# Loading the expert tiles' rows from the SyncE queue into eight buffers, in a fused four-layer kernel

### What is the reference?

```python
xf = x.reshape(-1, 512)                                  # 800 tokens
shared = silu(xf @ sw1[0]) @ sw2[0]                      # 512 -> 352 -> 512
scores = sigmoid(xf @ gate_w.T)                          # 16 experts in 4 groups
...                                                      # the two best groups, then the two best experts
combine = zeros((N, 16)).at[arange(N)[:, None], ti].add(tw)
out = shared
for e in range(16):
    out = out + combine[:, e:e + 1] * (silu(xf @ w1[e]) @ w2[e])
```

### Which lines change?

The rows of tile `k` land on the semaphore of the same tile's weights, which now counts four transfers of 16 instead of three. SyncE issues them: the first eight after the scatter, each later one when tile `k - 8` has left its weights' buffers, just ahead of the weights. The row buffers are eight slices of `got`, which is written only after the last tile. GpSimd keeps the scatter, the stores and the gather. `turn(k)` waits for the rows and the weights together.

```diff
-    NXS, NY, NWB = 3, 4, 8
+    NY, NWB = 4, 8
...
-        xs = [sb(f"xs{i}", [128, D]) for i in range(NXS)]
...
         got = sb("got", [128, NT, 2, D])
+        xs = [got[:, i // 2, i % 2, :] for i in range(NWB)]
...
             load(NE, s1, s2, s_in)
-            for k in range(NE + OVER):
+            def rows(k):
+                sp.dma_start(xs[k % NWB], xslot[128 * k:128 * (k + 1), :]).then_inc(w_in[k % NWB], 16)
+
+            for k in range(NWB):
+                load(k, w1_sb[k], w2_sb[k], w_in[k])
+            sp.wait_ge(scattered, 16 * 2 * NT)
+            for k in range(NWB):
+                rows(k)
+            for k in range(NWB, NE + OVER):
                 b = k % NWB
-                if k >= NWB:
-                    sp.wait_ge(o_full, k - NWB + 1)
                 if k == NE:
                     sp.wait_ge(eid_ready, 1)
                 e = k if k < NE else sp.value_load(eid[0:1, k - NE:k - NE + 1], min_val=0, max_val=NE - 1)
+                sp.wait_ge(o_full, k - NWB + 1)
+                rows(k)
                 load(e, w1_sb[b], w2_sb[b], w_in[b])
...
-            pool.wait_ge(scattered, 16 * 2 * NT)
-
-            def fetch(k):
-                if k >= NXS:
-                    pool.wait_ge(t_full, k - NXS + 1)
-                pool.dma_start(xs[k % NXS][:], xslot[128 * k:128 * (k + 1), :]).then_inc(xs_in[k % NXS], 16)
-
-            for k in range(NXS):
-                fetch(k)
             for k in range(NE + OVER):
                 pool.wait_ge(y_ready, k + 1)
                 pool.dma_start(yslot[128 * k:128 * (k + 1), :], y[k % NY][:]).then_inc(y_out[k % NY], 16)
-                if k + NXS < NE + OVER:
-                    fetch(k + NXS)
...
             def turn(k):
-                pe.wait_ge(xs_in[k % NXS], 16 * (k // NXS + 1))
+                pe.wait_ge(w_in[k % NWB], 64 * (k // NWB + 1))
...
             def hidden(k):
                 b = k % NWB
-                pe.wait_ge(w_in[b], 48 * (k // NWB + 1))
                 pe.wait_ge(t_copied, k + 1)
```

More of the change, by code:

```diff
@@ L1665, in layer1_moe @@
         scattered = sem("scattered")
-        xs_in = [sem(f"xs_in{i}") for i in range(NXS)]
         t_full, t_copied = sem("t_full"), sem("t_copied")
@@ L1796, in turn @@
                 for c in range(KC):
-                    mm = nc.tensor.transpose(pX[k % 2][:, c * 128:(c + 1) * 128], xs[k % NXS][:, c * 128:(c + 1) * 128], ident[:])
+                    mm = nc.tensor.transpose(pX[k % 2][:, c * 128:(c + 1) * 128], xs[k % NWB][:, c * 128:(c + 1) * 128], ident[:])
                 mm.then_inc(t_full, 1)
```

### Where does the old version spend its time?

The page is one execution under the profiler, slowest core; times in us unless marked ns, Lnnn a source line. Parts: engine busy times, 40 slices in busy tenths (PEclk is TensorE's granted clock), DMA queues, the critical chain, the costliest instruction groups (busy, mean ns, idle before and its releaser), DMA issues. The chain is left out here.

```text
span 2285.6 us, 32043 instructions
## 1 busy us (share of the span) xinstructions
PE 1815.0 (79%) x11311; PEld 1116.7 (49%) x11311; DVE 1204.6 (53%) x2486; ACT 992.4 (43%) x1933; POOL 153.5 (7%) x202
## 2 busy tenths in 40 slices
PE   5999999999999689994688887978898855454463
PEld 2554555555554474552355555646555534343352
DVE  4646456456464536778688877878885400000002
ACT  1434434334334432442488878878986100000000
POOL 0000000000000000000011111111110210000003
PEclk8999999999999799997699999999999877767676
DMA  8000000000000400110400000000000833433313
GB/s 266 14 4 13 17 4 13 17 0 17 17 0 4 180 1 28 37 31 0 175 2 2 2 2 2 1 2 1 1 1 2 283 120 104 138 104 114 128 37 109
DMA packets 48385, 113.74 MB, mean 50 GB/s; under 512 B 5442, under 2 KB 11502, under 8 KB 48270
## 3 DMA queue, kind: packets, MB, share of 16 engines
q1 hardware_dynamic: 41742, 90.87, 12.1%
q0 software_dynamic: 6528, 21.24, 2.6%
HBM read 90.86 MB, written 21.23 MB: 49 GB/s over the span
## 5 line engine op out<-in xcount | busy, mean ns | idle before, releaser
L1468 DVE TENSOR_REDUCE d_mx<-d_pS 128x1 f32<-128x1024 f32 (+1 forms) x300 | 346.7, 1156 | 74.1 <-PE d_pS L1165 67.2
L1165 PE MATMUL d_pS<-K3T,d_Q3T 96*128 96x512 bf16 (+1 forms) x1152 | 316.6, 387 | 72.9 <-DVE d_mx L1468 34.7
L1354 ACT ACTIVATE d_E<-d_pS,d_nm 128x1024 int16<-128x1024 f32 (+1 forms) x300 | 349.4, 1165 | 1.6 <-PE d_pS L1165 1.5
L1995 DVE COPY e_y<-e_pO 128x512 f32<-128x512 f32 x28 | 19.4, 692 | 404.5 <-PE e_pO L1820 404.5
L1362 ACT COPY d_IT<-d_pT 128x512 f32<-128x512 f32 (+1 forms) x300 | 170.4, 568 | 108.1 <-PE d_pT L1209 100.7
L1209 PEld LDWEIGHTS d_pT<-identb,d_I 128*128 128x128 bf16 x2300 | 160.2, 101 | 78.9 <-issue 20.7
L351 ACT ACTIVATE a_P<-a_pS,a_nm,a_qscale 100x461 f32<-100x461 f32 x128 | 94.2, 737 | 229.3 <-DVE a_nm L458 229.2
L1797 PE MATMUL e_pX<-ident,e_xs 128*128 128x128 f32 x112 | 30.4, 428 | 198.3 <-DMA e_xs<-xslot 198.3
L1209 PE MATMUL d_pT<-identb,d_I 128*128 128x128 bf16 x2300 | 185.8, 225 | 1.6 <-DVE d_I L1485 1.0
L1165 PEld LDWEIGHTS d_pS<-K3T,d_Q3T 96*128 96x128 bf16 x1152 | 86.7, 100 | 185.2 <-DVE d_mx L1468 87.8
L1864 ACT COPY e_xsT<-e_pX 128x512 f32<-128x512 f32 x28 | 16.4, 586 | 296.9 <-PE e_pX L1797 296.9
(11 more groups left out here) (310 smaller groups left out, 2864.5 us busy)
## 6 DMA issues: line engine op xcount, KB each, us to landing
e_w<-in_w SPq DMA_DIRECT2D x28, 704.0 KB, 4.4
e_w<-in_w SPq DMA_DIRECT2D x28, 512.0 KB, 5.9
xslot<-d_zero SPq DMA_DIRECT2D x28, 256.0 KB, 7.6
e_xs<-xslot POOLq DMA_DIRECT2D x28, 256.0 KB, 6.5
yslot<-e_y POOLq DMA_DIRECT2D x28, 256.0 KB, 6.3
a_kr<-in_ctxT SPq DMA_DIRECT2D x8, 722.0 KB, 4.1
scratch<-in_ctxF SPq DMA_DIRECT2D x11, 512.0 KB, 3.8
e_w<-in_w SPq DMA_DIRECT2D x28, 192.0 KB, 6.9
```

Source lines behind the costliest of these rows:

```text
L1165: mm = nc.tensor.matmul(out[:, a:a + n], Q3T[:, i, :], K3T[:, i, key + a:key + a + n], start=True, stop=True)
L1354: nc.scalar.activation(E[:, i % 2, key:key + keys], pE[s][:, 0:keys], ACT.Exp, bias=nm[:, i % 2, 0:1], scale=nm[:, i % 2, 1:2], accum_out= ...
L1468: nc.vector.tensor_reduce(mx[:, first + s:first + s + 1], pM[s][:, 0:PIECE[s][1]], AX, ALU.max)\
```

### How fast was the old version?

| | before |
|---|---|
| median of 3 runs | 2280.33 us (2278.54 to 2281.44) |
| the profiled execution's own time | 2287.31 us |
| its span in the trace | 2285.6 us |
| PE busy over the span | 1815.0 us (79%) |
| mean granted TensorE clock over the span | 0.896 |

### What happened to the run time?

Run time went down by 11.4%.

| | before | after |
|---|---|---|
| median | 2279.43 us (2278.12 to 2281.44) | 2021.00 us (2017.01 to 2023.40) |
| ratio of the two, 95% interval | | 0.8864 (0.8848 to 0.8880) |
| the profiled execution's own time; its span | 2287.31 us; 2285.6 us | 2023.40 us; 2021.6 us |
| PE busy over the span | 1815.0 us (79%) | 1747.7 us (86%) |
| mean granted TensorE clock over the span | 0.896 | 0.942 |

The kernel became 258.4 us faster.

A forecast was written before the change was run, and what follows sets the result against it. The serial path through GpSimd, no engine, bounds the expert loop. 28 tiles at 6.22 us (174) plus 4 for the start and 3 for transfers make 181 instead of 417 us: 2280.3 - 236 = 2044 us, 8 in 10 between 2032 and 2085.

The forecast's parts named there:

- the path and its end: Expert loop: fetch, its issue, VectorE copy and store's issue leave the serial GpSimd path; TensorE's work remains, 6.22 us a tile.
- Hidden (2.66 us) and output (2.58 us): TensorE's hidden and output products in each tile of the expert loop, priced at 2.66 and 2.59 us near full clock.
- a clock that stays low: Expert loop: hidden would remain near 4.6 us and the tile near 8.3 us, some 58 us more.
- transfers held to 113 GB/s: Expert loop: transfers kept at its present rate, 17.4 us a tile, about 2290 us; chance of slower 0.01.
- the size of a turn: Turn of each tile in the expert loop, without a wait and near full clock (0.97): 1.94 / 2 = 0.97 us.
- the start at the lower clock: Start of the expert loop, with TensorE at a lower clock: about 4 us added.
- an allowance for transfers: Expert loop: 3 us added for transfers that must keep up with TensorE, with eight buffers lending some five tiles of slack.
- a slip in the marks: Expert loop: 28 tiles at 6.22 us, each with an output of 2.59 us, 174 us, set against the measured 417.4 us.
- The transfers: Expert loop: 1,920 KB (1.97 MB) a tile at 326 GB/s take 6.0 us, just under TensorE's 6.22.
- A rival that was half right: Rival for the order-alone run: GpSimd's queue was slow, SyncE's is faster; 17 us a tile, about 2279 us; no chance given.

### Why the time fell by 258 us, and why that was more than predicted

**The main cause.** In the kernel before, GpSimd issued the fetch of a tile's rows only behind the store of the tile three earlier, the last that TensorE's program finishes ahead of the turn that needs those rows. Copy (0.70 us), store issue (0.54 us) and fetch (7.1 us) stood in the open, and TensorE sat idle for 194 of the loop's 417 us. (A hidden product and an output of the tiles between, together 5.25 us at full clock, do not need those rows, but stand behind that turn in TensorE's program; another order of TensorE's work was not run.) With the fetch issued three tiles earlier on the same GpSimd queue into the same three buffers, and nothing else changed, the kernel took 2023.25 us: the whole gain of the change (2021.00 us; as parts of the time before, 0.8861 and 0.8864). With the fetch issued one tile earlier it took 2062.23 us. With SyncE, eight buffers and the common semaphore, but the fetch held until the same result as before, it took 2163.47 us.

**Where the 259 us of the loop lie.** TensorE's idle time in it fell from 194 us to none, and its busy time from 223 to 158 us for the same products. The second part is the clock: the granted clock was 0.70, a mean of its two levels 1.2 and 2.4 GHz, behind waits of 4.9 to 8.9 us in each tile, and 1.00 once TensorE no longer stopped. With idle products put into the waits of the kernel before, the clock rose to 1.00, the hidden product fell from about 4.6 to 2.66 us, and the time fell by 62 us. The Trainium skill, page "TensorE: Matmul & The Clock Gate", Part 1, says that a gate halves the clock of a TensorE that has lately been idle; these traces agree, with 0.70 against 1.00.

**The step that held: the path and its end.** I forecast that the fetch, its issue, the copy and the store's issue leave the path and TensorE's own work remains. They did: 5.68 us a tile, with no wait for rows behind the first one. Hidden (2.66 us) and output (2.58 us) came as priced. The two dangers that I named did not come: a clock that stays low (it was 1.00) and transfers held to 113 GB/s (they moved 319 to 332 GB/s).

**The step that failed: the size of a turn.** I priced a turn at 1.94 / 2 = 0.97 us, from the loop's first two, and called that near full clock. The clock that I cited for it, 0.97, was that of the loop's last 9 us, in which no turn stands. The stretches of the kernel before, at the loop's start (us; PE, PEld, DVE, ACT, POOL busy; PE clock; DMA share; GB/s):

```profile
1834.26:1836.20 1.94, 1.94 (x9) 1.65 (x9) 0.00 (x0) 0.59 (x1) 0.00 (x0) 0.50 0.41 133
...
1839.58:1842.68 3.10, 3.10 (x30) 3.10 (x28) 0.00 (x0) 1.02 (x3) 0.00 (x0) 1.00 0.00 0
```

The first two turns ran at a clock of 0.50. The third one lay 4 us later in the same chain of before, at a clock of 1.00:

```profile
1836.20 3.38 PE e_pH L1808 x24
1839.58 0.44 PE e_pX L1797 x4
1840.02 2.66 PE e_pH L1808 x24
```

0.44 us, the time that every turn behind the first two has after the change. The rows that the prediction rested on do not hold this piece; in the chain it fills the gap between 1836.20 + 3.38 and 1840.02.

**The sum again.** The loop was forecast at 181 us and took 158.3. Of the 22.7 us, 28 x (0.97 - 0.44) = 14.8 are the turns; 2.1 the start at the lower clock, put at 4 us and measured at 1.9 (the first two turns and the first hidden product took 1.68 + 3.78 us after the change, against 0.88 + 2.66 at full clock); 3.0 an allowance for transfers that was not needed; and 2.6 a slip in the marks: 28 outputs were counted, while the 417.4 us end with the 27th; the rest is rounding. With the turn alone put right the forecast would have been 2029 us, still 3 us below the range; the allowances and the slip make up the rest. With the start as it was measured after the change, the sum is 28 x 5.68 - 2.6 + 1.9 = 158.3 us, and 2280.3 - 259 = 2021 us.

**The transfers.** I put them at 6.0 us a tile, just under TensorE's 6.22; at the real 5.68 us they are the slower of the two, and the rule "the slower one sets the pace" would have given 6.0. It did not, because only 20 of the 28 tiles load weights in the loop, the load is some five tiles (28 us) ahead, and a lag of 0.3 us a tile would add up to 6 us in 20 tiles. The trace shows the lag: of the transfers issued from 1838 to 1860 us, a tile's rows landed 4.6 us after their issue and the last of its weights 9.4 us (medians); of those issued from 1940 to 1952 us, 8.9 and 13.8 us, which is some 4.3 us more and still well within 28 us. The transfers ran at a share of 0.97 to 1.04 over 120 us and at 319 to 332 GB/s, and no product waited. By that lag I estimate that they would come to bound a longer loop of this kind; that was not run.

**A rival that was half right.** Another reading of the gain is that GpSimd's queue is slow and SyncE's fast. SyncE's queue does make a late fetch shorter, 2.8 us against 7.1, where it goes ahead of the weights and not beside them; on GpSimd's own queue the last five fetches of the kernel before, with no weights beside them, took 3.1 to 3.3 us. In the kernel before, GpSimd issued a store at 2043.29 and a fetch at 2043.82 us, while SyncE loaded weights. What the two queues then moved (packets, MB, share of the transfer engines; q0 is GpSimd's queue, q1 SyncE's), first from 2043.80 to 2047.50, then from 2047.50 to 2050.80 us:

```profile
q1 hardware_dynamic: 281, 1.00, 96.5%
...
q0 software_dynamic: 160, 0.52, 39.9%
q1 hardware_dynamic: 247, 0.44, 35.6%
```

For over 4 us behind the store's issue only weights moved; then both queues moved side by side. With no weights left, at 2179.67 us, GpSimd's queue began 1.1 us behind the store's issue. The Trainium skill, page "DMA: Bandwidth & Descriptors", section "Queues, rings and completion order", says that each DMA engine takes turns between the queues that have work for it; the second stretch agrees with that, the first does not show it. Why GpSimd's queue begins so late beside weights stays open. SyncE's queue is no part of the final gain: issued early on the GpSimd queue, the fetch took 8.0 us and the kernel 2023 us.

### What carries over to other kernels?

Where an engine issues a load behind a store in its own program, ask which result that store waits for, and how many tiles of work still lie between it and the load's use; here three places in GpSimd's program were worth 259 us, and one place 220. Waits cost TensorE twice, so price the work that remains by rows at the clock that the loop will then have, each with the clock of its own stretch, and look for gaps between the rows of a chain as well as at the rows. A load that is slower than before (8.0 for 7.1 us) is no loss if nobody waits for it.

### What did the runs show of the hardware that was not expected?

- Idle products in a wait made the kernel faster: 20 x 9 + 5 x 4 = 200 added products of 128x512 in f32, and 62 us less.
- A turn of four f32 128x128 transposes takes 0.44 us back to back at a clock of 1.00, half the time per piece of the hidden product's (2.66 us for 12), and 0.66 us at a clock of 1.00 behind a wait.
- The same 256 KB of rows land in 2.8 us ahead of the weights on SyncE's queue, in 3.1 us on GpSimd's queue without weights, and in 6 to 8 us there beside them.
- Behind a store and a fetch issued on GpSimd's queue beside weights, its first packet moved over 4 us after the store's issue; without weights it took 1.1 us.
